# Reordering the first shared-unit jobs of an attention and mixture-of-experts layer

**Profiler page.** How to read it: one execution, slowest core, us unless ns; L and a number is a source line. 1 busy time by engine, 2 the same in 40 slices (tenths; PEclk the granted TensorE clock), 3 DMA queues, 4 the chain that set the end, 5 groups by cost and what they waited for, 6 DMA issues and landing times. The chain is left out here.

```text
span 2223.9 us, 44083 instructions
## 1 busy us (share of the span) xinstructions
PE 2067.9 (93%) x17791; PEld 1101.3 (50%) x17791; DVE 1693.3 (76%) x2152; ACT 1407.7 (63%) x2741; POOL 676.1 (30%) x885
## 2 busy tenths in 40 slices
PE   7899999999999999999999999999878668999996
PEld 5343333344444444344444434444436557888886
DVE  7678888999998878899999988777746464555553
ACT  5146777788888877688888887777543223444442
POOL 2011111110111110111111022233365553877777
PEclk9589999999999999999999999999988789999998
DMA  7433311123311111611121220100011443555552
GB/s 243 105 68 65 65 37 35 42 76 58 82 55 57 48 48 46 112 36 47 57 67 57 64 95 29 33 20 20 13 66 65 181 163 108 118 117 119 118 127 52
DMA packets 123406, 167.70 MB, mean 75 GB/s; under 512 B 17361, under 2 KB 95698, under 8 KB 122434
## 3 DMA queue, kind: packets, MB, share of 16 engines
q1 hardware_dynamic: 109040, 147.40, 23.6%
q0 software_dynamic: 14016, 17.45, 4.5%
q10 hardware_dynamic: 146, 0.03, 0.0%
HBM read 89.96 MB, written 76.03 MB: 75 GB/s over the span
## 5 line engine op out<-in xcount | busy, mean ns | idle before, releaser
L980 DVE TENSOR_REDUCE mx<-S 128x2 f32<-128x1024 f32 (+3 forms) x1152 | 1278.3, 1135 | 193.2 <-PE S L850 122.2
L950 ACT ACTIVATE prob<-ST 128x512 f32<-128x512 f32 (+3 forms) x2304 | 1170.0, 561 | 393.5 <-PE ST L871 315.1
L897 PE MATMUL O<-prob,V 128*17 128x256 f32 (+1 forms) x8704 | 677.6, 384 | 7.3 <-POOL prob L818 7.3
L850 PE MATMUL S<-K,Q 48*128 48x512 f32 (+3 forms) x2304 | 561.9, 485 | 33.3 <-DVE mx L980 22.2
L871 PE MATMUL ST<-Q,K 49*128 49x512 f32 (+3 forms) x2304 | 482.3, 414 | 32.8 <-ACT prob L950 23.5
L850 PEld LDWEIGHTS S<-K,Q 48*128 48x128 f32 x2304 | 219.3, 187 | 462.8 <-issue 283.2
L818 POOL TENSOR_SCALAR_AFFINE_SELECT prob<-prob 128x512 f32<-128x512 f32 x128 | 81.6, 638 | 894.2 <-ACT prob L950 894.2
L897 PEld LDWEIGHTS O<-prob,V 128*17 128x17 f32 x8704 | 145.0, 95 | 299.6 <-issue 283.4
L871 PEld LDWEIGHTS ST<-Q,K 49*128 49x128 f32 x2304 | 220.4, 187 | 115.5 <-ACT prob L950 87.6
L1701 PE MATMUL gate_up<-hhi,wup 128*128 128x512 f32 x608 | 204.6, 397 | 0.0
L1813 ACT ACTIVATE sg<-gate_up 128x512 f32<-128x512 f32 x92 | 55.2, 600 | 183.5 <-PE gate_up L1701 152.0
(11 more groups left out here) (236 smaller groups left out, 1693.4 us busy)
## 6 DMA issues: line engine op xcount, KB each, us to landing
late<-cwt SPq DMA_DIRECT2D x76, 256.0 KB
lists<-wbd SPq DMA_DIRECT2D x132, 138.0 KB, 2.3
parts<-wcut SPq DMA_DIRECT2D x108, 128.0 KB, 2.1
units<-parts SPq DMA_DIRECT2D x18, 768.0 KB, 6.3
Q<-qs SPq DMA_DIRECT2D x192, 64.0 KB, 2.3
xs<-lists SPq DMA_DIRECT2D x19, 552.0 KB
K<-ks SPq DMA_DIRECT2D x18, 512.0 KB, 9.2
wraw<-in_wcat SPq DMA_DIRECT2D x54, 128.0 KB, 2.1
```

The lines of the kernel that those rows point to most:

```text
L850: ins = pe.matmul(out[:, ab, 0:w], Q[g, n % QR, p, r * P:(r + 1) * P], K[G % 2][g, p, c * BW:c * BW + w], start=True, stop=not diag)
L897: ins = pe.matmul(O[32 * a:32 * a + VC, c0:c1], V[:, G, k, VC * a:VC * (a + 1)], prob[:, s % NP, a, c0:c1], start=s in FIRST and h == 0, s ...
L950: act.activation(prob[:, s % NP, 2 * p + ab, c0:BW], ST[i % ST_BANKS][:, c0:BW], ACT.Exp).then_inc(s_exp, 1)
L980: dve.tensor_reduce(mx[:, n % 2, a:a + step + 1:step, c], S[slot % S_RING][:, :, 0:w], AX_X, ALU.max).then_inc(s_free, 1)
```

**Starting point.**

| | us |
|---|---|
| median of 3 runs | 2221.47 |
| lowest, highest | 2204.57, 2236.78 |
| the profiled execution's own time | 2225.63 |
| its span | 2223.9 |
| TensorE busy | 2067.9 (93%) |
| VectorE busy | 1693.3 (76%) |
| ScalarE busy | 1407.7 (63%) |
| GpSimd busy | 676.1 (30%) |

**Reference program.**

```python
mod = (silu(c) @ wmod)                       # sa, ca, ga, sb, cb, gb; ga, gb kept off zero
h = layernorm(x) * (1 + ca) + sa
x = x + ga * (causal_attention(h; Wq, Wk, Wv) @ Wu.T + bu)
h = layernorm(x) * (1 + cb) + sb
scores = sigmoid(h @ gate_w.T)               # 16 experts in 4 groups of 4
sfc = scores + gate_bias
groups = top_2(sum of the 2 best sfc of each group)
topk = top_4(sfc inside these groups)
cw = 2.5 * scores[topk] / sum(scores[topk])
y = sum over e of cw[e] * (silu(h @ Wg[e].T) * (h @ Wu[e].T)) @ Wd[e].T
shared = (silu(h @ Ws_g.T) * (h @ Ws_u.T)) @ Ws_d.T
out = x + gb * (h + y + shared)
```

**Modification.** Block 2's logits leave the attention, so it joins the last group: the groups become 7, 6, 5; 4, 3; 2, 1, 0. The shared jobs start with blocks 2, 1, 0, and the transposes of each are copied by ScalarE to `hn` as well, from which the logits are made; the extra transposes X go. VectorE norms blocks 3, 2, 1 and 0, in two halves (`ND`). Block 2's base goes behind all other events. The second group is ranked inside the attention, its routing steps half a step apart; its count stands ahead of the projections. Bases of reloaded blocks get homes in the buffers of blocks 1 and 0. GpSimd sends 3 scatters, a power, 3 scatters, a power, the bases, and the last 10 scatters only after the Silu that follows the Sigmoid. `project` leaves pieces for VectorE when the score jobs are 1.5 behind their target.

```diff
-CHAINS = ((5 * TPB, 3 * TPB), (2 * TPB, 3 * TPB), (0, 2 * TPB))
-CHAIN_OF = [2, 2, 1, 1, 1, 0, 0, 0]
+CHAINS = ((5 * TPB, 3 * TPB), (3 * TPB, 2 * TPB), (0, 3 * TPB))
+CHAIN_OF = [2, 2, 2, 1, 1, 0, 0, 0]
...
-SOON = [0, 0, 0.5, 5, 5, 5, 6, 6]
+SOON = [0, 0, 0.5, 4, 4, 5, 6, 6]
+ON_POOL = (4, 5, 6, 7)
...
     at = now + SOON[b]
     work = [(at, "PT", b), (at + 1.0, "PP", b), (at + 2.0, "VA", (b, 0)), (at + 3.0, "VA", (b, 2)), (at + 3.1, "PW", b)]
-    if b == CHAINS[1][0] // TPB:
-        work += [(at + 4.0, "ND", b)]
+    if b not in ON_POOL:
+        work += [(at + 4.0, "ND", (b, 0)), (at + 5.0, "ND", (b, 1))]
         at -= 2.5
     else:
         work += [(at + 4.0 + 1.2 * i, "NP", (b, i)) for i in range(3)]
-    work += [(at + 8.5, "PX", b), (at + 9.5, "PL", (b, 0)), (at + 10.5, "PL", (b, 2)), (at + 8.0, "PB", (b, 0)),
-             (at + 9.2, "PB", (b, 2))]
+    late = 99.0 if b in KEPT else 0.0
+    work += [(at + 8.0 + late, "PB", (b, 0)), (at + 9.2 + late, "PB", (b, 2))]
     if b not in KEPT:
-        work += [(at + 12.0, "XS", b), (at + 14.0, "XL", b - XR)]
+        work += [(at + 8.5, "PX", b), (at + 9.5, "PL", (b, 0)), (at + 10.5, "PL", (b, 2)),
+                 (at + 12.0, "XS", b), (at + 14.0, "XL", b - XR)]
         if b > XR:
             work += [(at + 16.0, "XB", b - XR)]
     g = CHAIN_OF[b]
-    if b == CHAINS[g][0] // TPB:
-        work += [(at + 11.0, "SG", g)] + [(at + 11.5 + i, "RT", (g, 3)) for i in range(12)]
+    if b == CHAINS[g][0] // TPB and g < 2:
+        apart = 1.0 if g == 0 else 0.5
+        work += [(at + 11.0, "SG", g)] + [(at + 11.5 + apart * i, "RT", (g, 3)) for i in range(12)]
         if g == 0:
             at += 23.5
             work += [(at, "CN", g)] + [(at + 0.5 + i, "RT", (g, 3)) for i in range(5)]
...
     def project(now):
         taken = False
         while due and due[0][0] <= now and not taken:
+            if due[0][1] in ON_VECTOR and target(now) - sent[0] >= 1.5 and now < len(STEPS):
+                break
             _, kind, e = due.pop(0)
...
-        project(len(STEPS) + 99)
+        project(len(STEPS) + 999)
...
-def normalise(dve, t, b):
+def normalise(dve, t, b, shift):
...
+    if not shift:
+        dve.wait_ge(r["s_rstd"], o + 1)
...
+        linked(dve, t, "s_norm", ins)
+    else:
+        for i in range(TPB):
...
-    own = [CHAINS[1][0] // TPB] + [b for b in ROW_ORDER if b != CHAINS[1][0] // TPB]
+    own = KEPT + ROW_ORDER[:-XR]
...
-    tail = [b for b in KEPT if b not in CHAIN_BLOCKS[1]]
+    tail = KEPT[1:]
...
-    rest = {0: [("N", 1)], 1: [("X", tail[0])], 2: [("L", tail[0])], 3: [("X", tail[1])], 4: [("L", tail[1])],
-            7: [("N", 2)]}
...
-    uses = [("T", 0)]
+    uses = [("T", 0), ("L", KEPT[0])]
...
-    chain_steps = 9
+    chain_steps = 12
...
-        turned = [t["yT"], t["hn"]]
...
+        turned = [t["yT"], sg[:, :, :]]
+        home = dict(zip(reloaded, (xb, x_of(t, tail[0]), x_of(t, tail[1]), x_of(t, tail[0]), x_of(t, tail[1]))))
+        before = {b: reloaded[i - 2] for i, b in enumerate(reloaded) if i >= 3}
...
+                def load_base(i):
+                    b = reloaded[i]
+                    if i == 0:
                         need("xn", s_xn, NB)
+                    elif b in before:
+                        need("took", s_took, job_of[("S", before[b])] + 1)
                     else:
-                        need("took", s_took, job_of[("S", b)])
-                    sp.dma_start(xb, d["x1"][b].rearrange("p (i c) -> p i c", c=D)).then_inc(s_xb, 16)
+                        need(f"out{tail[i - 1]}", s_out[tail[i - 1]], 16)
+                    sp.dma_start(home[b], d["x1"][b].rearrange("p (i c) -> p i c", c=D)).then_inc(s_xb[b], 16)
 
                 def load_tile(r):
                     if r == 0:
-                        need("took", s_took, job_of[("S", reloaded[-1])] + 1)
+                        need("took", s_took, job_of[("S", reloaded[0])] + 1)
...
                 units = iter(range(EARLY, U))
-                for u in itertools.islice(units, 3):
-                    load_unit(sp, t, d, u)
-                load_base(reloaded[0])
-                for u in itertools.islice(units, 3):
-                    load_unit(sp, t, d, u)
-                for q, b in enumerate(own):
-                    if b == tail[0]:
+
+                def load_units(n):
+                    for u in itertools.islice(units, n):
+                        load_unit(sp, t, d, u)
+
+                load_units(3)
+                load_base(0)
+                load_units(2)
+                for i, b in enumerate(KEPT):
+                    store(b)
+                    load_units(2)
+                    if i:
+                        load_base(i)
+                for i, b in enumerate(reloaded[:-1]):
+                    if i == 3:
                         need("table", s_table, 1)
                         load_tile(0)
-                        break
                     store(b)
-                    if 0 < q < len(reloaded):
-                        load_base(reloaded[q])
-                    for u in itertools.islice(units, 2):
-                        load_unit(sp, t, d, u)
-                for u in units:
-                    load_unit(sp, t, d, u)
+                    load_units(2)
+                    if 0 < i < 3:
+                        load_base(i + 2)
                 for r in range(NTILES):
-                    if r == 0:
-                        store(tail[0])
                     weights(r)
                     if r == 0:
-                        store(tail[1])
+                        store(reloaded[-1])
...
                 biased(pool, t, tail[1])
-                for b in tail:
-                    power(pool, t, b)
-                    for step in range(3):
-                        normalise_step(pool, t, b, step)
                 need("rows", s_rows, 2)
                 need("sent", t["s_sent"], sent_upto(0))
-                for n in range(CHAINS[1][0], sum(CHAINS[1])):
-                    for k in range(TG):
+                second = itertools.product(range(CHAINS[1][0], sum(CHAINS[1])), range(TG))
+                for b in tail:
+                    for n, k in itertools.islice(second, 3):
                         scatter_tile(pool, t, d, n, k)
+                    power(pool, t, b)
                 need("pj", s_pj, 1)
                 for b, i in itertools.product(tail, (0, 2)):
                     base(pool, t, b, i, t["yT"][:, 0, :].rearrange("p (i n) -> p i n", n=D))
+                need("sg", s_sg, finished_at[("L", tail[1])] + 2)
+                for n, k in second:
+                    scatter_tile(pool, t, d, n, k)
...
+                    if kind == "L":
+                        need("hn", s_hn, KEPT.index(x) + 1)
                         ins = logits(pe, t, tp, range(TPB))
...
                     turn_rows(pe, t, t["y"][:, TPB * b:TPB * b + TPB, :], out).then_inc(s_yt, 1)
+                need("mask", rt["s_mask"], 2)
+                count_places(pe, t, 1, pair[0][:, 0, :]).then_inc(s_cn, 1)
+                need("cc", s_cc, 1)
                 for i, out in enumerate((pair[0], ya2)):
                     need("yc", s_yc, i + 1)
                     project_rows(pe, t, out, turned[i]).then_inc(s_pj, 1)
+                finish_row_block(("L", KEPT[0]))
...
+                def keep_turned(q):
+                    if q:
+                        need("tp", s_tp, written[("L", KEPT[q - 1])])
+                    need("tp", s_tp, written[("T", q)])
+                    act.activation(t["hn"], tp[:, :, :], ACT.Copy).then_inc(s_hn, 1)
...
-                high(1)
+                keep_turned(0)
+                finish_row_block(("L", KEPT[0]))
...
+                    if it < 2:
+                        need("pj", s_pj, 2)
                     act.activation(sg[:, it % 2, :], hg[it % 2], ACT.Silu).then_inc(s_sg, 1)
...
-                        if 0 < q < len(jobs) - 1:
+                        if q < len(jobs) - 1:
                             high(q + 1)
+                        if q + 1 < len(KEPT):
+                            keep_turned(q + 1)
...
+                    if q < len(KEPT):
+                        need("hn", s_hn, q + 1)
...
-                        need("xb", s_xb, 16 * (reloaded.index(b) + 1))
...
                         need("sent", t["s_sent"], sent_upto(CHAIN_OF[b]))
-                        ins = dve.tensor_tensor(rows_of(t, b), xb, ya[:, :, :], ALU.add)
+                        ins = dve.tensor_tensor(rows_of(t, b), home[b], ya[:, :, :], ALU.add)
...
-                def placed(g):
-                    yield from at_least(finished_at[("N", g)])
-                    need("tp", s_tp, written[("N", g)])
+                def placed(g, which, count, counts):
+                    need(which, count, written.get(("N", g), 1))
                     n = 2 * CHAINS[g][1] * NG
-                    yield dve.tensor_copy(rt["counted"][:, 0:n], tp[:, 0, 0:n])
```

(22 more changed lines are left out.)

39 lines of the change are left out of this document (16 added, 23 removed).

**Outcome.** Change in run time: -1.0%.

The changed kernel takes 2189.8 us, the median of ten runs (2177.7 to 2218.7); the kernel before, run beside it ten times, 2212.4 (2201.1 to 2249.9). The ratio is 0.990, with a 95% interval of 0.986 to 0.994: 13 to 31 us faster, which is clear of zero and inside 2%. Some executions of either kernel run one or two per cent longer at a lower granted clock; the ratios here compare the others. The forecast was 2190. The profiled execution took 2183.4 us, its span is 2181.6, its mean granted clock 0.969.

A forecast was written before the change was run, and what follows sets the result against it. It took a chain of five stretches before the first routed tile as the bound: -4.5 - 22 - 19 + 10 - 7 = -42.5, plus 11 for a hold, gives -31.5, so 2190 us from the median 2221.47; 8-in-10 range 2166 to 2218.

The forecast's parts named there:

- A: End of the attention, from the 2242nd exponential to the experts' stage's first transposition: forecast -4.5 us, ends -13 and +3.
- B: From the experts' stage's first transposition to the last group's Sigmoid's end: forecast about -22 us, ends -26 and -15.
- C: Ranking the last group, from the Sigmoid's end to that group's first scatter: forecast -19 us, ends -3 and -22.
- D: The last group's scatters on GpSimd: 24 instead of 16, at 1.27 us each, forecast +10 us.
- E: From the last scatters to the first weighted product: -7 us for the tile's load, +11 for a hold beside the burst.
- the late hold's +11: Last burst of scatters: ScalarE is held 14 us, less 3 us to spare, adding 11 us.
- The rival that the parting does nothing: Splitting the second group's scatters around the Sigmoid: its Silu is still held 16 us at the same place; 2206, chance 0.08.
- I keep one scatter period: -7: First routed tile's load: no longer issued 8.1 us after the burst, but about one scatter period after; -7 us.
- if the shared items are late instead, this is lost: Way to the first weighted product: the -7 us is lost if the shared items finish late; at most 3 us to spare.
- I expect 14 of it: Last burst: ScalarE's 9.30 us of idle after the old burst becomes 14 us with 24 scatters for 16.
- The rival without a late hold: Scatter bursts beside the experts: neither holds any engine; -42.5 us, 2179, chance 0.34.
- three marks of being wrong: Stage's end waits longer for GpSimd's base; block 1's norm holds TensorE 10 us; idle of unknown release grows beyond 25 us.

The follow-up runs named there:

- e9: The changed kernel with block 2's base back at its old place inside the attention; ratio 0.991 to the kernel before.
- e7: The kernel before with only its second group's scatters split: six early, 18 after the Silu that follows the Sigmoid; ratio 0.999 to the kernel before.
- e1: The changed kernel with all 16 scatters of the second group sent ahead of the Sigmoid; ratio 0.985 to the kernel before.
- e12: The changed kernel without GpSimd's wait for the Silu behind the Sigmoid before its ten scatters; ratio 0.988 to the kernel before.
- e3: The changed kernel with the first expert tile's load moved ahead of the store of block 6; ratio 0.986 to the kernel before.
- e5: The changed kernel with the last 24 scatters in threes behind the Silus of items 7 to 14; 2176.7 us, ratio 0.982 to the kernel before.
- e2: The changed kernel with all unit loads issued at the start of the experts' stage; ratio 0.988 to the kernel before.
- e6: The changed kernel with the last 24 scatters whole, but started behind the Silu of item 11; ratio 0.986 to the kernel before.
- e8: The changed kernel with block 3's norm back on GpSimd; ratio 0.995 to the kernel before.

**Why the prediction came out right.**

The time of 2190 was met to 0.2 us, and that is in part luck. It was reached by taking 31.5 us off 2221.5, the median of three runs; the ten runs beside the changed kernel put the kernel before at 2212.4, and the change is worth 22.6 us by the medians, 13 to 31 by the interval, so 31.5 lies just beyond it. The direction and most of the terms hold in the profiled pair (measured, forecast): A -7.0, -4.5; B -27.2, -22; C -18.1, -19; D +9.6, +10; E +9.8, +4 (-7 and the late hold's +11). Sum -32.9 against -31.5. A further -7.2 lay ahead of the 2242nd exponential: -10.6 up to the 1850th, where both kernels run the same instructions, so that it isn't of the change, and +3.4 from there, where the change shifts the order of the row work, within what traces of one code differ by. And -2.2 lay behind the first weighted product: together the 42.3 us between the two spans. The medians differ by 22.6. The profiled execution of before was 13 us above the median of its ten runs, that of after 6 below; more than that the runs don't settle.

*Attention.* The wait for GpSimd went by 5.6 us (forecast 4), the barrier grew by 5.2 (forecast 3, "exposed but for about 2 us"): 1677.5 to 1682.8 us is base, all behind the last clearing, released by VectorE's norm (the 1677.53 row, and e9). These two nearly cancel; what is left is TensorE's own work, busy for 53.3 us and then 45.7 at nearly the same mean clock (0.87 and 0.88): 7.6 less, where the transposes and logits were priced at 3.6. Two other traces near that clock agree: e7, with the old attention, took 65.0 us, and e1, with the new one, 58.6. The sign of the sum was right; its two waits were priced some 2 us too small each, its work at half.

*To the Sigmoid.* TensorE's idle fell from 17.3 to 4.4 us, by 12.9; the prediction took off 9.3 + 5.9 and added 3, and the 3 are the 2.81 of block 1's norm. What was mis-sized is TensorE's work: 52.3 to 38.0 us, 14.3 less, where my items, transposes, logits and clock make 9.6. The granted clock rose from 0.77 to 0.93. Busy time times clock, an estimate of the work at full clock, fell from 40.3 to 35.3 us, by 5.0, near the 4.1 of the other terms; that leaves 9.3 us to the clock, for which 5.5 was too little. So the Sigmoid came 42.2 us into the stage, not 47.

*Ranking.* -18.1 against -19, for a reason that is half wrong. The Silu's 17.15-us hold did go because the burst was broken up; it was a burst of 24, and became 6 and 10. The Sigmoid has nothing to do with it, and the wait for its Silu, which I took for the cure, costs 4.6 us (e12). The rival that the parting does nothing fell: as the only edit, in e7, it frees that Silu and takes 8.7 us off C. The Trainium skill, ScalarE: Activation LUTs, What ACT_TABLE_LOAD costs, has a switch copy a set that is already on the engine at a fixed cost; e12 agrees: 1.28 us in mid-burst, and the Silu right behind it. I had let that rule stand for "the hold stays"; it only says that the table is not its cause.

*Last scatters and the way to the first product.* D is as forecast. The step that failed is "I keep one scatter period: -7": the tile was loaded 20.4 us behind the burst. Even so the load was not the loss (e3: 0.6 us). The alternative that the prediction named, "if the shared items are late instead, this is lost", is what happened, by the term "I expect 14 of it": the hold was 24.0 us. It was sized from the 16-scatter burst as 9.30 x 24/16; but that burst had held ScalarE three times, 0.28 + 3.94 + 9.30 = 13.5 us, and 13.5 x 24/16 = 20 would have been nearer. E came out 9.8 us longer where the two terms made 4. The rival without a late hold fell; by e5 its absence is worth 10.4 us here.

Of the three marks of being wrong, the stage's end did wait longer for GpSimd's base; the other two stayed below their bounds (2.81 of 10 us, and 24.0 of 25, barely). One sum in the range is off: 2179 has the attention's -4.5 in it already, so the attention's best end, -13, lies 8.5 below it, at 2170.5; 2166 takes off all 13.

**What to carry to other kernels.**

When a long wait has no known releaser, look at what runs throughout it on the other engines, whether the input that the wait was for was ready, and then move the suspect by twenty microseconds: if the wait moves with it, it belongs to it. A run of scatters from GpSimd is cheaper in small pieces tied to the other engines' progress than in one burst, as long as its end is not the bound; here the traces show it, at 10 of 2190 us. And work that is moved off a busy place is not free at the next: block 2's base cost 5 us at the barrier, and 3.8 beside a norm.

**What the runs showed of the hardware.**

Back-to-back scatters (128 rows of 276 numbers each, 1.27 us apart) delay other engines' releases: one of 24 held ScalarE's next Silu 16 to 18 us in nine traces, and TensorE's instructions came 0.7 to 2.8 us apart for some 13 us where it had work. With a pause of 0.7 to 2.5 us after every three but the first, 1.2 us of hold was left. It doesn't need the unit loads beside it (e2). It isn't a wait for instructions to be loaded: the packets of the instruction queues in the nine traces show none during these holds or at their ends (in the changed kernel one at 1764.0 us and the next at 1802.2). What came late is the word that TensorE had finished, 15.0 us (e6) and 20.8 us (changed kernel) behind the end of the up projection in question. What inside the chip is short, and whether the pause counts or the landings that it lets catch up, wasn't shown.

VectorE is slowed beside GpSimd: four scalar-tensor-tensor instructions of 128x256 took 5.41 us beside GpSimd's two-input instructions of 128x512 (1.25 to 1.34 us each) and 1.72 without. The Trainium skill, SBUF — State Buffer, SBUF: two separate sides, has the two exclude each other for whole instructions on a shared port; the row agrees, at 3.7 us for one norm half, inside the "under 5 us in all" that the prediction kept for it.

After a 4.21-us wait TensorE's granted clock was 0.50, the lower of its two levels (1.2 of 2.4 GHz), over the next 15.6 us, though it was busy 14.85 of them (e8). The wait isn't shown to be the cause: in e5, where the longest wait of TensorE in the same stretch of code was 1.7 us, the clock was 0.50 over 8.3 us (1652.9 to 1661.2) in which it was busy throughout.
